# A graph attention stage: q as two one-pass parts, and the accumulator's addition on TensorE

### Which function is being tuned?

```python
def _L1_gnn_ref(nfeat, attn_bias, Wq, Wk, Wv, Wo, src, dst):
    n = nfeat.shape[0]
    q = (nfeat @ Wq.T).reshape(n, HEADS, HEAD_DIM) / SCALING
    k = (nfeat @ Wk.T).reshape(n, HEADS, HEAD_DIM)
    v = (nfeat @ Wv.T).reshape(n, HEADS, HEAD_DIM)
    attn = jnp.einsum('ehd,ehd->eh', k[src], q[dst])
    attn = attn + attn_bias
    m = jax.ops.segment_max(attn, dst, num_segments=n)
    a = jnp.exp(attn - m[dst])
    s = jax.ops.segment_sum(a, dst, num_segments=n)
    a = a / s[dst]
    out = jax.ops.segment_sum(v[src] * a[:, :, None], dst, num_segments=n)
    return out.reshape(n, FEAT) @ Wo.T

x = x + _L0_gnn_ref(_layernorm(x), edge_weight, ...)
x = x + _L0_ffn_ref(_layernorm(x)[None], ...)[0]   # 32 experts, one for each node
x = x + _L1_gnn_ref(_layernorm(x), edge_attr_8, ...)  # 8 heads of 32, edge_attr_8 is the bias
x = x + _L1_ffn_ref(_layernorm(x)[None], ...)[0]   # 8 experts, two for each node
```

### What does the change do?

q is stored as two fp32r parts (the rounded value and the rest), and the product with the one-hot matrix, itself now fp32r, is two one-pass matmuls that add up in PSUM. The step's sum takes the old accumulator in as a third float32 matmul (by the identity), and ScalarE copies the result back to the accumulator; VectorE's addition is gone. The tables of walls between destinations (`wall`, `first_pen`, `last_pen`) come out of one matmul with 385 columns and one copy, where a matmul with 128 columns, two operations of ScalarE and two of VectorE made them. The larger q takes the room of six row buffers, and the six lie now where x was: x is written to memory in `project_qkv` and read back in `project_out`. The order of the lists changes: TensorE does the softmax chain's part before the sums, ScalarE before weights and one-hots; fade comes one step earlier, and so do the weights. The loops of `project_out` are written out.

```diff
-        s.x = ctx.enter_context(nc.sbuf_tensor("x", [P, NT * D], F32))
+        s.x_mem = ctx.enter_context(nc.sbuf_tensor("x", [128, NT * D], F32))
+        s.x = s.x_mem[0:P, :]
...
+        s.x_away = nc.dram_tensor("x_away", (P, NT * D), F32, kind="Internal").ap()
...
+def written_out(tiles, parts, ring=RING):
+
+    for q in range(-max(lead for lead, _ in parts), tiles):
+        for lead, fn in parts:
+            if 0 <= q + lead < tiles:
+                fn(q + lead, (q + lead) % ring, (q + lead) // ring)
+
...
-        with nc.sbuf_tensor("at_q", [P, NT * D], F32) as s.q:
+        with nc.sbuf_tensor("at_q", [P, NT, 2, D], F32R) as s.q:
...
-                nc.vector.tensor_scalar_mul(s.q[:, ds(q * D, D)], s.bank[2 + k % 2][0:P, 0:D], QSCALE).then_inc(q_ok, 1)
+                bank = s.bank[2 + k % 2][0:P, 0:D]
+                here = s.q[:, ds(q, 1), :, :].rearrange("p n c f -> p (n c) f")
+                nc.vector.tensor_scalar_mul(here[:, 0, :], bank, QSCALE).then_inc(q_hi, 1)
+                dve.wait_ge(q_hi, q + 1)
+                nc.vector.scalar_tensor_tensor(out=here[:, 1, :], in0=bank, scalar=QSCALE, in1=here[:, 0, :],
+                                               op0=ALU.mult, op1=ALU.subtract).then_inc(q_ok, 1)
...
+            for n in range(0, NT, GT):
+                sp.dma_start(s.x_away[:, n * D:(n + GT) * D], s.x[:, n * D:(n + GT) * D]).then_inc(x_out, 16)
...
+            sp.wait_ge(x_out, LN_PIECES * 16)
...
-        own = RR - 9
+        own = RR - 15
...
+        slots += [s.x_mem[:, i * G * 2 * D:(i + 1) * G * 2 * D] for i in range(6)]
...
-        hot_t = sb("hotT", [P, HT, BE])
+        hot_t = sb("hotT", [P, HT, BE], F32R)
...
-        sid = sb("sid", [128, 128])
+        diffs = sb("diffs", [128, 385])
...
-        dst_t, first_pen, last_pen = (sb(nm, [128, 128]) for nm in ("dstT", "fpen", "lpen"))
+        walls = sb("walls", [128, 385])
+        wall, first_pen, last_pen = walls[:, 0:129], walls[:, 129:257], walls[:, 257:385]
...
                 node = pe.value_load(s.step_node[0:1, q:q + 1], min_val=0, max_val=NT - 1)
+                of_tile = s.q[:, ds(node, 1), :, :].rearrange("p n c f -> p (n c f)")
                 pe.wait_ge(copied, q + 1)
                 if q >= 2:
                     pe.wait_ge(timed, q - 1)
                 for g in range(G):
-                    last = nc.tensor.matmul(s.bank[2 + q % 2][:, g * D:(g + 1) * D],
-                                            hot_t[:, q % HT, g * TE:(g + 1) * TE], s.q[:, ds(node * D, D)],
-                                            start=True, stop=True)
+                    for part in range(2):
+                        last = nc.tensor.matmul(s.bank[2 + q % 2][:, g * D:(g + 1) * D],
+                                                hot_t[:, q % HT, g * TE:(g + 1) * TE], of_tile[:, part * D:(part + 1) * D],
+                                                start=(part == 0), stop=(part == 1))
                 last.then_inc(spread, 1)
 
             def sums(q):
+                node = pe.value_load(s.step_node[0:1, q:q + 1], min_val=0, max_val=NT - 1)
                 pe.wait_ge(put, q + 1)
                 pe.wait_ge(weighed, q + 1)
                 if q >= 2:
                     pe.wait_ge(added, q - 1)
                 for g in range(G):
-                    last = nc.tensor.matmul(s.bank[6 + q % 2][0:P, 0:AD], hot[:, q % HR, g, :],
-                                            wv[:, q % WV, g, :, :].rearrange("p h e -> p (h e)"),
-                                            start=(g == 0), stop=(g == G - 1))
-                last.then_inc(summed, 1)
+                    nc.tensor.matmul(s.bank[6 + q % 2][0:P, 0:AD], hot[:, q % HR, g, :],
+                                     wv[:, q % WV, g, :, :].rearrange("p h e -> p (h e)"),
+                                     start=(g == 0), stop=False)
+
+                if q > 0:
+                    pe.wait_ge(added, q)
+                if q % GK == 0:
+                    pe.wait_ge(faded, q // GK + 1)
+                nc.tensor.matmul(s.bank[6 + q % 2][0:P, 0:AD], s.ident[0:P, 0:P], s.acc[:, ds(node * AD, AD)],
+                                 start=False, stop=True).then_inc(summed, 1)
...
-                    nc.tensor.matmul(square, wide_dst[:, :], sid[:, :], start=True, stop=True).then_inc(dst_tr, 1)
+                    nc.tensor.matmul(walls_in, wide_dst[:, :], diffs[:, :], start=True, stop=True).then_inc(dst_tr, 1)
...
-                j = group_at(q, 5)
+            def fades(q):
+                j = group_at(q, 4)
...
                     spreads(q + 1)
+                softmax(q)
                 if 0 <= q - LAG - 1 < STEPS:
                     sums(q - LAG - 1)
-                softmax(q)
+                fades(q)
...
+            def keeps(q):
+                node = act.value_load(s.step_node[0:1, q:q + 1], min_val=0, max_val=NT - 1)
+                act.wait_ge(summed, q + 1)
+                nc.scalar.copy(s.acc[:, ds(node * AD, AD)], s.bank[6 + q % 2][0:P, 0:AD]).then_inc(added, 1)
...
-                    nc.scalar.copy(dst_t[:, :], square).then_inc(dst_ok, 1)
-                    act.wait_ge(dst_ok, j + 1)
-                    nc.scalar.activation(last_pen[:, :], dst_t[:, :], ACT.Identity, bias=dst_t[:, 127:128], scale=-1.0
-                                         ).then_inc(far_ok, 1)
+                    nc.scalar.copy(walls[:, :], walls_in).then_inc(dst_ok, 1)
...
-            for q in range(STEPS + LAG + 1):
+            for q in range(STEPS + LAG + 2):
+                if 0 <= q - LAG - 2 < STEPS:
+                    keeps(q - LAG - 2)
                 if q + 2 < STEPS:
                     copies(q + 2)
+                softmax(q)
+                if 0 <= q - LAG + 1 < STEPS:
+                    weights(q - LAG + 1)
                 if q + 4 < STEPS:
                     hots(q + 4)
-                if 0 <= q - LAG < STEPS:
-                    weights(q - LAG)
-                softmax(q)
 
         @block.vector
...
-            def adds(q):
-                here = accumulator(q)
-                dve.wait_ge(summed, q + 1)
-                if q > 0:
-                    dve.wait_ge(added, q)
-                if q % GK == 0:
-                    dve.wait_ge(faded, q // GK + 1)
-                v.tensor_tensor(here, here, s.bank[6 + q % 2][0:P, 0:AD], ALU.add).then_inc(added, 1)
-
             def after_product(q):
-                j = q // GK
-                if q % GK == 6 and j < NG:
-                    dve.wait_ge(dst_ok, j + 1)
-                    v.tensor_tensor(wall[:, 1:128], dst_t[:, 1:128], dst_t[:, 0:127], ALU.subtract).then_inc(wall_ok, 1)
-                if q % GK == 7 and j < NG:
-                    v.tensor_scalar(first_pen[:, :], dst_t[:, :], dst_t[:, 0:1], None, ALU.subtract).then_inc(wall_ok, 1)
...
+            def before_times(q):
+                j = group_at(q, 4)
                 if j is not None:
...
-                j = group_at(q, 6)
+                j = group_at(q, 5)
...
-            v.tensor_scalar_mul(sid[:, :], s.ident[:, :], -FAR_STEP).then_inc(prep, 1)
+            v.memset(diffs[:, 0:129], 0.0)
+            v.tensor_tensor(diffs[:, 129:257], s.ident[:, 0:1].to_broadcast([128, 128]), s.ident[:, :], ALU.subtract)
+            link(v.tensor_tensor(diffs[:, 257:385], s.ident[:, :], s.ident[:, 127:128].to_broadcast([128, 128]), ALU.subtract))
+            link(v.tensor_tensor(diffs[:, 1:128], s.ident[:, 0:127], s.ident[:, 1:128], ALU.subtract))
+            v.tensor_scalar_mul(diffs[:, :], diffs[:, :], FAR_STEP).then_inc(prep, 1)
...
+                before_times(q)
                 if 0 <= q - LAG < STEPS:
                     times(q - LAG)
                 after_times(q)
-                if 0 <= q - LAG - 2 < STEPS:
-                    adds(q - LAG - 2)
             dve.wait_ge(added, STEPS)
...
+            for p in range(LN_PIECES):
+                a, b = p * GT * D, (p + 1) * GT * D
+                sp.dma_start(s.x[:, a:b], s.x_away[:, a:b]).then_inc(x_in[p], 16)
...
-            stages(pe, NT, [(2, turns), (0, products)])
+            written_out(NT, [(2, turns), (0, products)])
...
+                dve.wait_ge(x_in[q // GT], 16)
...
-            stages(dve, NT, [(4, scales), (1, adds), (0, stats)])
+            written_out(NT, [(4, scales), (1, adds), (0, stats)])
...
-            stages(act, NT, [(0, copies)])
+            written_out(NT, [(0, copies)])
```

More of the change, by code:

```diff
@@ L1528, in project_qkv @@
         loaded, h_in, turned, copied, made, q_ok, kv_ok = (sem(nm) for nm in ("ld", "h", "tr", "cp", "mm", "q", "kv"))
-        scale_link, var_ok, std_ok = (sem(nm) for nm in ("sl", "vr", "sd"))
+        scale_link, var_ok, std_ok, q_hi, x_out = (sem(nm) for nm in ("sl", "vr", "sd", "qh", "xo"))
         stored = [sem(f"st{k}") for k in range(RING)]
@@ L1640, in attend @@
         wv = sb("wv", [128, WV, G, NH, HE])
-        sid = sb("sid", [128, 128])
+        diffs = sb("diffs", [128, 385])
```

(19 more changed lines are left out.)

### What does the profiler show before the change?

How to read it: one execution, slowest core, us unless ns; L and a number is a source line. 1 busy time by engine, 2 the same in 40 slices (tenths; PEclk the granted TensorE clock), 3 DMA queues, 4 the chain that set the end, 5 groups by cost and what they waited for, 6 DMA issues and landing times. The chain is left out here.

```text
span 2392.0 us, 36998 instructions
## 1 busy us (share of the span) xinstructions
PE 1766.4 (74%) x8944; PEld 1293.7 (54%) x8944; DVE 1469.1 (61%) x3073; ACT 858.5 (36%) x2493; POOL 1085.9 (45%) x1168
## 2 busy tenths in 40 slices
PE   5299996765971674878888888888776079999970
PEld 3154443322661442456666666666555069999970
DVE  5354332222674344378888888888865068888863
ACT  0200000000120111355555555555412069999950
POOL 5766777775352103176666666666501700000016
PEclk9986998887975896989999999999985579999995
DMA  9992633434031672276666666666503266666634
GB/s 373 401 243 46 148 75 79 101 79 97 4 125 57 206 230 87 82 203 178 171 172 175 170 177 171 173 176 170 146 5 143 96 247 233 230 231 230 232 104 148
DMA packets 172939, 383.62 MB, mean 160 GB/s; under 512 B 64901, under 2 KB 117654, under 8 KB 156203
## 3 DMA queue, kind: packets, MB, share of 16 engines
q1 hardware_dynamic: 87422, 173.65, 21.2%
q0 software_dynamic: 57824, 142.00, 21.2%
q10 hardware_dynamic: 27554, 66.40, 10.4%
HBM read 282.08 MB, written 99.86 MB: 160 GB/s over the span
## 5 line engine op out<-in xcount | busy, mean ns | idle before, releaser
L345 POOL DMA_INDIRECT adj_dram<-ga_row,ga_to x416 | 399.9, 961 | 156.0 <-issue 118.2
L1728 PE MATMUL bank<-af_wv,af_hot 128*125 128x264 f32 x928 | 264.6, 410 | 127.7 <-DVE at_acc L1924 87.0
L625 PE MATMUL bank<-ga_adj,h 125*128 125x512 f32 (+1 forms) x700 | 294.3, 571 | 84.9 <-issue 84.5
L1697 POOL DMA_INDIRECT af_rows<-kv_dram,step_src x210 | 210.1, 1000 | 207.8 <-POOLq L1521 86.8
L515 DVE TENSOR_TENSOR sideT<-sideT,bank 128x512 f32<-128x512 f32 (+1 forms) x196 | 119.1, 620 | 270.3 <-PE bank L625 270.3
L1728 PEld LDWEIGHTS bank<-af_wv,af_hot 128*125 128x125 f32 x928 | 165.1, 193 | 210.9 <-ACT af_wv L1820 151.7
L625 PEld LDWEIGHTS bank<-ga_adj,h 125*128 125x128 f32 x700 | 131.4, 198 | 238.7 <-issue 238.3
L1717 PE MATMUL bank<-at_q,af_hotT 125*128 x928 | 252.7, 396 | 4.8 <-issue 1.9
L1469 POOL DMA_INDIRECT m1b_back<-m_y_dram,m_place x50 | 48.2, 964 | 416.8 <-PEq L1456 401.8
L1314 PE MATMUL bank<-m1e_xT,m1e_w 128*128 128x256 f32 x1536 | 230.3, 287 | 6.4 <-DVE m1e_xT L1427 6.0
L1333 PE MATMUL bank<-m1e_w,m1e_hid 128*128 128x256 f32 x1536 | 224.7, 283 | 0.0
(11 more groups left out here) (347 smaller groups left out, 3317.0 us busy)
## 6 DMA issues: line engine op xcount, KB each, us to landing
adj_dram<-zero SPq DMA_DIRECT2D x25, 1562.5 KB, 17.2
ga_adj<-adj_dram ACTq DMA_DIRECT2D x25, 1367.2 KB
m1e_w2raw<-in_m_w SPq DMA_DIRECT2D x32, 1028.0 KB, 7.3
h<-in_m_w SPq DMA_DIRECT2D x32, 1024.0 KB, 5.9
m_x_dram<-zero SPq DMA_DIRECT2D x9, 1562.5 KB, 12.8
m0e_w<-in_m_w SPq DMA_DIRECT2D x56, 192.5 KB, 3.4
h<-m_x_dram SPq DMA_DIRECT2D x32, 256.0 KB, 7.1
m_y_dram<-zero ACTq DMA_DIRECT2D x32, 256.0 KB, 2.3
```

Source lines behind the costliest of these rows:

```text
L345: pool.indirect_dma_start(s.adj_dram, bass.IndirectOffsetOnAxis(to[:, b:b + 1], 0), total[:, b:b + 1], None).then_inc(landed[k], 16)
L625: last = nc.tensor.matmul(s.bank[u % BANKS][:, 0:b - a], stat, adj[0:rows, j % SLOTS_A, a:b], start=(j == lo), stop=(j == hi - 1))
L1697: pool.indirect_dma_start(rows[q % RR][:, g, :], None, s.kv_dram, bass.IndirectOffsetOnAxis(s.step_src[:, q * G + g:q * G + g + 1], 0)).th ...
L1728: last = nc.tensor.matmul(s.bank[6 + q % 2][0:P, 0:AD], hot[:, q % HR, g, :], wv[:, q % WV, g, :, :].rearrange("p h e -> p (h e)"), start= ...
```

### How fast was the old version?

| | us |
|---|---|
| median of three launches | 2440.54 |
| lowest, highest | 2418.74, 2449.17 |
| the profiled execution, and its span | 2393.75, 2392.0 |
| TensorE (PE) busy in the span | 1766.4 |
| VectorE (DVE) busy | 1469.1 |
| GpSimd (POOL) busy | 1085.9 |
| ScalarE (ACT) busy | 858.5 |

### Faster or slower?

New time over old: 0.9591, so faster.

The changed kernel took 2311.34 us (median of four launches, 2305.36 to 2355.77), against 2429.64 us (2396.77 to 2449.17) for the kernel before. The ratio is 0.9591, with an interval of 0.9481 to 0.9701: faster by 4.1%. The medians alone would give 0.951; the ratio leaves out launches more than 1.5% above the fastest of their kernel, so that it sets three launches of 2305.4 to 2312.7 us against two of 2396.8 and 2418.7 us. The profiled execution has a span of 2311.0 us, against 2392.0 us before.

The account below looks back on a forecast made before the run. Mutual waits of TensorE and VectorE set the old step; TensorE and GpSimd floors near 2.55 us bound the new one. Saving 77 us, less 7 for x and a little from loops, 2440 less 72 gave 2368 us, range 2315 to 2418.

Parts of the forecast that it names:

- TensorE and VectorE are both loaded, and the addition ties them: Steady attention: TensorE busy 2.52 us, VectorE 2.67 of a 3.08 us step; TensorE waits 68.2 us in 600 for VectorE's addition.
- TensorE's work stays at 2.55 us a step: Attention step: cheaper q products and the added third matmul of the sum cancel, leaving TensorE at about 2.55 us.
- The two parts of q were to take 0.60 us off a step: Product with q on TensorE: 1.08 us a step becomes 0.48, as four one-pass matmuls at 0.12 us.
- The third matmul was to add 0.58 us: Accumulator sum on TensorE: the third matmul costs half of 167.9 us over 146 steps, 0.58 us a step.
- GpSimd needs 2.54 us a step: Gathers in attention: two a step, 0.96 us each with 0.31 us of issue after each, 2.54 us.
- The step goes to 2.75 us and saves 77 us: Attention step: 2.75 us expected, 0.33 us less in each of 232 steps, 77 us in all.
- the 0.20 us that I left for waits: Attention step: from floors near 2.55 us to 2.75, for softmax chain waits and the sum tied to ScalarE's previous copy.
- Writing x out and back costs 7 us: Projection: writing x to memory and reading it back may cost 7 us.
- The way to no gain: Attention: TensorE, waiting for accumulator copy and fade, keeps 3.05 us a step, 2440 us total; chance of within 2%: 0.23.

### Why the gain came, and where the prediction was wrong

**The main cause is the order of the lists.** With the new order alone on the kernel before, `attend` took 659.0 us, where it took 753.7 before and 659.6 with the full change. With the old order put back in the changed kernel it took 801.8. Of the order, TensorE's part (its share of the softmax chain ahead of the sums) gave 63 us alone, ScalarE's (chain and weights ahead of the one-hots, weights a step earlier) 25 us alone. A small part is TensorE's clock: from 1200 to 1600 us the kernel before was granted 0.98, those with the new order or a part of it 1.00. By an estimate, 2% of TensorE's 2.54 us a step is 0.05 us, at most 12 us in 232 steps. So of the 25 us half may be the clock; of the 95 us most is not.

The timeline shows how. Here the kernel before passes one link of the chain: VectorE writes `af_edgein`, TensorE spreads it (L1759), ScalarE copies the result to `af_edgecol`.

```profile
1614.79 0.60 DVE L1980 TENSOR_TENSOR af_edgein<-af_scar,af_ptab 1x128 f32<-1x128 f32 x2
...
1615.24 0.42 DVE L1924 TENSOR_TENSOR at_acc<-at_acc,bank 125x264 f32 x1
...
1615.80 1.13 PE L1728 MATMUL bank<-af_wv,af_hot 128*125 128x264 f32 x4 [1.80 <-DVE at_acc L1924]
...
1616.85 0.52 PEld L1759 LDWEIGHTS bank<-ones,af_edgein 1*128 1x128 f32 x4 [0.35 <-issue]
...
1617.49 0.16 ACT L1836 COPY af_edgecol<-bank 128x2 f32<-128x2 f32 x1 [2.55 <-PE bank L1759]
```

`af_edgein` is complete at 1614.79 + 0.60 = 1615.39 us. TensorE could spread it then, but its list has the sums (L1728) first, and these wait for VectorE's addition, which started at 1615.24. The link runs at 1616.85, ScalarE's copy at 1617.49, 2.10 us after `af_edgein` was complete. Behind that copy, in ScalarE's own list, stand the next step's copy, one-hots and weights; VectorE needs the weights for its product and addition, and the next sums need those. The waits of the kernel before, 1100 to 1600 us (total us, times, longest), show both ends of this loop, the sums' weight load that stands for the copy of the weights, and ScalarE that stands for the link:

```profile
PEld bank L1728 <- ACT af_wv L1820: 109.6, 76, 2.2
...
ACT af_edgecol L1836 <- PE bank L1759: 52.5, 20, 2.9
```

In the kernel after:

```profile
1404.41 0.61 DVE L2000 TENSOR_TENSOR af_edgein<-af_scar,af_ptab 1x128 f32<-1x128 f32 x2
...
1405.08 0.52 PEld L1787 LDWEIGHTS bank<-ones,af_edgein 1*128 1x128 f32 x4 [0.55 <-DVE af_edgein L2000]
...
1405.72 0.16 ACT L1871 COPY af_edgecol<-bank 128x2 f32<-128x2 f32 x1 [0.65 <-PE bank L1787]
...
1405.84 1.13 PE L1750 MATMUL bank<-af_wv,af_hot 128*125 128x264 f32 x4 [0.15 <-issue]
```

`af_edgein` is complete at 1405.02, the link starts at 1405.08, the copy at 1405.72, 0.70 us later, and the sums come behind. The Trainium skill, "PSUM — Partial Sum Buffer", section "Engine vs sequencer instructions", says that the queues of ScalarE, VectorE and GpSimd are strictly first in, first out, and that matmuls start and complete in program order. By that rule a ready link cannot pass a waiting sum, and the trace agrees: 1.46 us between ready and start before, 0.06 after. Over 500 us ScalarE waited for this link 20 times before, 2.6 us each (52.5 us), and 24 times after, 0.64 us each (15.3 us).

Point by point:

- *TensorE and VectorE are both loaded, and the addition ties them; taking it off VectorE shortens the step.* Wrong, and the main error. TensorE did stand 56.3 us in 500 for the addition, but the addition was late, not long: it came at the end of a chain of waits. With the addition left on VectorE and everything else changed, `attend` took 656.6 us. With the order alone changed and the addition on VectorE, the wait for it was 6.3 us in 500; with TensorE's list alone reordered, 22.0 us. I read the last releaser as the cause, and passed over the waits on the chain.
- *TensorE's work stays at 2.55 us a step.* It did (2.53), but by luck, since no term of it held. The terms as written out add up to 2.50. The two parts of q were to take 0.60 us off a step, by one-pass matmuls at 0.12 us, 0.48 a step; they measured 0.18 and 0.72, and with the parts and the new tables on top of the new order TensorE's busy time in a step, from 1100 to 1600 us, fell by 0.28 us (2.41 to 2.13). The third matmul was to add 0.58 us and added 0.41 (2.13 to 2.53). The order itself, for which no term stood, took 0.13 us (2.54 to 2.41). Times of groups overlap on TensorE: in the kernel after they add up to 621 us where the engine was busy for 473.8, so the time of a group is more than what leaves with it. The Trainium skill, "FP8 and Floating Point Precision", section "TensorE Precision Notes", gives true float32 four passes through the array. By it two one-pass parts would take half of the float32 product; the trace shows 0.72 us for 1.08, two thirds, so here the measurement decides.
- *GpSimd needs 2.54 us a step.* Too low: with nothing to wait for, 373 gathers took 386.7 us, so a step takes 2 x (1.04 + 0.30) = 2.68 us. That is the step of the kernel after, but the gathers do not set it: halving them left `attend` at 657.8 us, where leaving out one part of q (less work for TensorE) took it to 647.5.
- *The step goes to 2.75 us and saves 77 us.* It went to 2.67 us, and `attend` gave 94 us. The forecast was near, by luck: the 0.20 us that I left for waits came from no row, and the order, which I had named only as chain waits that remain, is nearly the whole of the gain.
- *Writing x out and back costs 7 us.* Near, though no row stood behind it: 8.5 us in `project_qkv`, less 1.7 in `project_out`.
- *2368 us, in 2315 to 2418.* Measured 2311.3 us, just under the range; the forecast gain of 3.0% stands against 4.1%. The starting point counts for much here: the forecast subtracted from 2440.5 us, while launches of the kernel before took from 2388.8 to 2449.3 us. The ratio of 0.9591 on 2440.5 us gives 2341 us, inside the range and 27 us under the forecast.
- *The way to no gain: TensorE waits each step for the accumulator's copy and each group for fade.* This did not happen in the change. With the old order put back, half of it did: TensorE stood 26.2 us in 500 for the faded accumulator but only 2.4 us for the copy. The larger waits were ScalarE's for the third matmul (86.8 us) and VectorE's for the weights (79.3 us), and `attend` took 801.8 us, longer than before the change.

What moved between the engines was neutral. With q in float32 the third matmul costs 50 us of `attend` (659.0 with the order alone, 708.6 with the matmul, the new tables and x written out too), and the two parts of q give 49 of them back (659.6). With both left out VectorE is 98% busy, with both in TensorE is 95% busy, and the step is the same. In the full change it is TensorE's work that holds the step, as leaving out one part of q shortened `attend` to 647.5 us; for the other kernel it was not tested.

### What carries over to other kernels?

When in-order engines hand a chain of small operations round, put the links of the chain ahead of the bulk work in every list, before moving work from one engine to another; here the order was worth 95 us, and the moved work nothing. A long wait on an operation says that it came late, and not that it is expensive: ask what delayed it, follow the chain back, and compare when its input was ready with when it started. And price a move of work only after checking which limit comes next: here less work for TensorE gave 12 us before the gathers held the step, and half the gathers on top gave 8 us more before something else did. Last, change one thing at a time where you can: the sum of this change was near its forecast, and only the runs with the order alone and with the old order put back showed where the gain came from.

### What did the runs show of the hardware?

- The instruction of a gather mostly takes 0.95 us, and some take up to 2.0 us. From 1200 to 1440 us none of 169 reached 1.0 us with TensorE's list alone reordered, and none of 90 with one gather a step. In the kernel before it was 6 of 156, with ScalarE's list alone reordered 20 of 162, and in the three kernels that issue almost without a break 40 to 56 of about 180. So the mean goes from 0.95 us to 1.03 or 1.04. Long ones come with a fast run of gathers, but not by that alone (20 of 162 against 0 of 169). Why is open. One group of each kind, without and with long ones:

```profile
L1697 POOL DMA_INDIRECT h<-kv_dram,step_src x132 | 124.7, 945 | 56.1 <-DVE af_wv L1910 36.0 <-issue 20.1
```

```profile
L1716 POOL DMA_INDIRECT h<-kv_dram,step_src x136 | 143.4, 1055 | 41.4 <-issue 41.4
```

- A one-pass matmul of 128 x 256 is priced by its run, at a granted clock of 1.0: 0.12 us each among hundreds, 0.18 us each in fours between float32 work (0.72 us a step). In pairs, with one part of q left out, it is 0.24 us each (74.0 us for 305, 0.49 us a step). Two more in a run add 0.23 us, so each adds about 0.12, and a run bears some 0.25 us more, by an estimate from these two. That is the time of a group, which on TensorE overlaps that of its neighbours.

```profile
L1738 PE MATMUL bank<-at_q,af_hotT 125*128 x305 | 74.0, 324 | 2.3 <-issue 0.9
```
